# Score stage of a typed graph layer: where the angles and the one-hot rows are made

### What does this kernel compute?

```python
N, E, H, TD, PROJ, DK = 6250, 200000, 4, 32, 192, 56
K, Q, V = (typed_linear(x, W, b, node_type) for W, b in ((Wk, bk), (Wq, bq), (Wv, bv)))
e0, e1, e2 = (cos(log(edge_attr[:, c] + 1.0)[:, None] * w_time + b_time) for c in range(3))

def edge_msgs(Kn, Qn, Vn, ek, eq):
    k = concatenate([Kn, ek], axis=1).reshape(-1, H, DK)
    q = concatenate([Qn, eq], axis=1).reshape(-1, H, DK)
    att = einsum('ehd,ed->eh', k, q.sum(axis=1)) / sqrt(DK)
    v = concatenate([Vn, ek], axis=1).reshape(-1, H, DK)
    return att, v

att, v = edge_msgs(K[row], Q[col], V[row], e1, e2)
att_i, v_i = edge_msgs(K[col], Q[row], V[col], e2, e1)
# softmax of att over edges with one col (att_i: one row), weighted sum of v and e0 per node,
# a typed linear layer, a residual and two layer norms
```

### Which lines change?

TensorE no longer transposes one-hots, transposes logarithms or multiplies out angles. The lowest digit of each edge's owner (a number below 128) is cast to bf16 as before, stored to DRAM by SyncE (`lows_d`, 128 x 8 for a step), and read back with all 1,024 numbers to each of the 128 partitions (256 KB in SBUF). ScalarE turns them into transposed one-hots: the absolute value of the digit less the partition's number, then 1 less that, cut at zero. VectorE makes the angles from the records in SBUF: a multiplication by the frequencies, an addition of the phases, the rounding to whole turns and the subtraction, all four over 128 x 768. `angle_table`, which built a block-diagonal matrix by 34 small DMAs, gives way to `angle_factors`, with two. The PSUM banks that are freed give the owners' rows four banks instead of three. The three logarithms are stored in another order, and a column `k.minus` holds the partitions' negated numbers.

```diff
--- before.py
+++ after.py
@@ -137,7 +139,8 @@
         @block.vector
         def _(dve):
             link, _ = chain(dve, s_dve)
-            dve.wait_ge(s_pool, 3)
+            dve.wait_ge(s_pool, 4)
+            link(nc.vector.tensor_scalar(k.minus[:], pid[:], -1.0, None, ALU.mult))
             link(nc.vector.tensor_copy(k.ident_b[:], k.ident[:]))
             link(nc.vector.tensor_copy(k.ramp[:], ramp_i[:]))
             link(nc.vector.tensor_copy(k.ramp16[:], bc(k.ramp[:], 2, 16)))
...
@@ -818,35 +822,25 @@
                 pool.wait_ge(s_scat[par], (NG // 2) * 16 * SG)
-def angle_table(nc, k, S, s, w_time, b_time, blk):
-
-
-    G, TD, REC = S.G, S.TD, S.REC
-    F3 = 3 * TD
-    wb = s.sb("wb", [1, 2 * TD])
-    bq = s.sb("bq", [1, F3])
-    s_w, s_dve, s_blk = s.sem("w"), s.sem("dve"), s.sem("blk")
+def angle_factors(nc, S, s, w_time, b_time, fac):
+
+
+    TD = S.TD
+    wb = s.sb("wb", [P, 2, TD])
+    s_w, s_dve = s.sem("w"), s.sem("dve")
     block = s.ctx.enter_context(nc.Block())
     @block.sync
     def _(sp):
-        sp.dma_start(wb[:, 0:TD], w_time.unsqueeze(0)).then_inc(s_w, 16)
-        sp.dma_start(wb[:, TD:2 * TD], b_time.unsqueeze(0)).then_inc(s_w, 16)
-        sp.wait_ge(s_blk, 1)
-        for t in range(G):
-            r = t * REC
-            for word, col in ((0, 1), (1, 2), (2, 0)):
-                sp.dma_start(blk[r + word:r + word + 1, t * F3 + col * TD:t * F3 + (col + 1) * TD], wb[:, 0:TD]).then_inc(s_w, 16)
-            sp.dma_start(blk[r + S.ONE:r + S.ONE + 1, t * F3:(t + 1) * F3], bq[:]).then_inc(s_w, 16)
-        sp.wait_ge(s_w, 32 + 64 * G)
+        sp.dma_start(wb[:, 0, :], bc(w_time, 0, P)).then_inc(s_w, 16)
+        sp.dma_start(wb[:, 1, :], bc(b_time, 0, P)).then_inc(s_w, 16)
     @block.vector
     def _(dve):
         link, _ = chain(dve, s_dve)
-        link(nc.vector.memset(blk[:], 0.0))
         dve.wait_ge(s_w, 32)
-        link(nc.vector.tensor_scalar(wb[:, 0:2 * TD], wb[:, 0:2 * TD], 1.0 / (2 * math.pi), None, ALU.mult))
-        nc.vector.tensor_scalar(bq[:].rearrange("p (a b) -> p a b", a=3), bc(wb[:, TD:2 * TD], 1, 3), 0.25, None, ALU.add).then_inc(s_blk, 1)
+        link(nc.vector.tensor_scalar(fac[:, 0, :], wb[:, 0, :], 1.0 / (2 * math.pi), None, ALU.mult))
+        link(nc.vector.tensor_scalar(fac[:, 1, :], wb[:, 1, :], 1.0 / (2 * math.pi), 0.25, ALU.mult, ALU.add))
 def ring(j, size):
...
@@ -891,19 +885,16 @@
         at = [s.sb(f"at{n}", [P, G, H + 1]) for n in range(2)]
         of = [s.sb(f"of{n}", [P, G], I32) for n in range(R)]
         lob = [s.sb(f"lob{n}", [P, G], BF16) for n in range(2)]
-        oh = s.sb("oh", [P, P, G], BF16)
+        near = s.sb("near", [P, P, G], BF16)
         ohT = [s.sb(f"ohT{n}", [P, G, P]) for n in range(2)]
-        logT = k.below[0:G * REC, :]
+        turns = s.sb("turns", [P, G, F3])
         frac = s.sb("frac", [P, G, F3])
-        pG = [s.pb(f"pG{n}") for n in range(3)]
+        pG = [s.pb(f"pG{n}") for n in range(NB)]
         pQ = [s.pb(f"pQ{n}", [P, G, DK]) for n in range(2)]
-        pO = s.pb("pO", [P, G, P], BF16)
-        pX = s.pb("pX")
-        pU = [pX[:, 0:XT].rearrange("p (t f) -> p t f", f=F3), s.pb("pU", [P, HG, F3])[:]]
-        (s_tab, s_oh, s_ot, s_otc, s_gat, s_ev, s_own, s_att, s_dve, s_sco, s_clr, s_turn, s_lob, s_of, s_lt, s_ltc, s_sin, s_sinv, s_q) = [
-            s.sem(n) for n in ("tab", "oh", "ot", "otc", "gat", "ev", "own", "att", "dve", "sco", "clr", "turn", "lob", "of",
-                               "lt", "ltc", "sin", "sinv", "q")]
-        s_u, s_tu, s_fr, s_as = [[s.sem(f"{n}{h}") for h in range(2)] for n in ("u", "tu", "fr", "as")]
+        (s_tab, s_near, s_far, s_otc, s_gat, s_ev, s_own, s_att, s_dve, s_sco, s_clr, s_turn, s_lob, s_of, s_fr, s_sin, s_sinv, s_q) = [
+            s.sem(n) for n in ("tab", "near", "far", "otc", "gat", "ev", "own", "att", "dve", "sco", "clr", "turn", "lob", "of",
+                               "fr", "sin", "sinv", "q")]
+        s_as, s_low = [[s.sem(f"{n}{h}") for h in range(2)] for n in ("as", "low")]
         s_row, s_v, s_mid, s_fwd = [[s.sem(f"{n}{h}") for h in range(R)] for n in ("row", "v", "mid", "fwd")]
         s_rec = [s.sem(f"rec{h}") for h in range(4)]
         block = ctx.enter_context(nc.Block())
...
@@ -924,8 +915,22 @@
                 q = ring(j, 4)
                 sp.dma_start(rec[q][:], recs_v[:, bass.ds(n * G, G), :]).then_inc(s_rec[q], 16)
+            def store_lows(n, j):
+                h = ring(j, 2)
+                sp.wait_ge(s_lob, n + 1)
+                sp.dma_start(lows_d[bass.ds(n * P, P), :], lob[h][:]).then_inc(s_low[h], 16)
+
+            def load_lows(n, i, j):
+                sp.wait_ge(s_otc, n)
+                sp.wait_ge(s_low[ring(j, 2)], 16 * (turn_of(i, j, 2, PER) + 1))
+                sp.dma_start(near[:].rearrange("p e t -> p (e t)"), bc(lows_d[bass.ds(n * P, P), :].rearrange("p t -> (p t)"), 0, P)).then_inc(s_near, 16)
+
             for n in range(4):
                 records(n, n)
+            for n in range(3):
+                store_lows(n, n)
+                if n < 2:
+                    load_lows(n, 0, n)
             for a, b, c in ((0, PROJ, 0), (S.KW, S.TW, PROJ)):
                 if NO > 1:
                     sp.dma_start(tab[:, 0:NO - 1, c:c + b - a],
...
@@ -937,9 +942,14 @@
                 h, q = ring(j, 2), ring(j, R)
                 if left >= 4:
                     sp.wait_ge(s_own, n + 1)
+                    sp.wait_ge(s_fr, n + 1)
                     records(n + 4, j + 4)
+                if left >= 2:
+                    load_lows(n + 2, i, j + 2)
                 sp.wait_ge(s_sinv, n + 1)
                 sp.dma_start(spill[:, bass.ds(n * G, G), :], row[q][:, :, 0:2 * TD + PROJ]).then_inc(s_v[q], 16)
+                if left >= 3:
+                    store_lows(n + 3, j + 3)
                 sp.wait_ge(s_att, n + 1)
                 sp.dma_start(runs[:, bass.ds(n * G, G), :], at[h][:]).then_inc(s_as[h], 16)
                 sp.wait_ge(s_sco, n + 1)
...
@@ -988,7 +998,7 @@
             def lows(n, i, j):
                 q = ring(j, 4)
                 act.wait_ge(s_rec[q], 16 * (turn_of(i, j, 4, PER) + 1))
-                act.wait_ge(s_oh, n - 1 if not isinstance(n, int) else max(n - 1, 0))
+                act.wait_ge(s_low[ring(j, 2)], 16 * turn_of(i, j, 2, PER))
                 nc.scalar.activation(lob[ring(j, 2)][:], rec[q][:, :, S.LO], ACT.Copy).then_inc(s_lob, 1)
             def sources(n, i, j):
...
@@ -1005,38 +1015,32 @@
                 nc.scalar.activation(pb[r][:, :, S.SC + H:S.SC + H + 1], rec[q][:, :, S.SRC:S.SRC + 1], ACT.Copy)
                 nc.scalar.activation(at[h][:, :, H:H + 1], rec[q][:, :, S.OWN:S.OWN + 1], ACT.Copy).then_inc(s_own, 1)
-            def whole_turns(n):
-                act.wait_ge(s_sinv, n)
-                for u in range(2):
-                    act.wait_ge(s_u[u], n + 1)
-                    act.wait_ge(s_fr[u], n)
-                    nc.scalar.activation(frac[:, u * HG:(u + 1) * HG, :], pU[u], ACT.Copy, bias=MAGIC).then_inc(s_tu[u], 1)
-
             def gathered(n, j):
                 h, q = ring(j, 2), ring(j, R)
                 act.wait_ge(s_sco, n - 1 if not isinstance(n, int) else max(n - 1, 0))
                 for t in range(G):
                     act.wait_ge(s_gat, n * G + t + 1)
-                    nc.scalar.activation(pb[q][:, t, 0:PROJ], pG[t % 3][:, 0:PROJ], ACT.Copy)
-                    nc.scalar.activation(kc[h][:, t, 0:DK + PROJ], pG[t % 3][:, PROJ:GW], ACT.Copy).then_inc(s_ev, 1)
+                    nc.scalar.activation(pb[q][:, t, 0:PROJ], pG[t % NB][:, 0:PROJ], ACT.Copy)
+                    nc.scalar.activation(kc[h][:, t, 0:DK + PROJ], pG[t % NB][:, PROJ:GW], ACT.Copy).then_inc(s_ev, 1)
             def queries(n, j):
                 act.wait_ge(s_ev, (n + 1) * G)
                 act.wait_ge(s_att, n)
                 nc.scalar.activation(pQ[0][:], kc[ring(j, 2)][:, :, 0:DK], ACT.Copy).then_inc(s_q, 1)
-            def transposed(n, j):
-                act.wait_ge(s_ot, n + 1)
+            def one_hots_of(n, j):
+                act.wait_ge(s_near, 16 * (n + 1))
+                act.wait_ge(s_otc, n)
+                nc.scalar.activation(near[:], near[:], ACT.Abs, bias=k.minus[:]).then_inc(s_far, 1)
                 if not (isinstance(n, int) and n < 2):
                     act.wait_ge(s_gat, (n - 1) * G)
-                nc.scalar.activation(ohT[ring(j, 2)][:], pO[:], ACT.Copy).then_inc(s_otc, 1)
-                act.wait_ge(s_lt, n + 1)
-                nc.scalar.activation(logT, pX[0:G * REC, XT:XT + P], ACT.Copy).then_inc(s_ltc, 1)
+                act.wait_ge(s_far, n + 1)
+                nc.scalar.activation(ohT[ring(j, 2)][:], near[:].rearrange("p e t -> p t e"), ACT.Relu, bias=1.0, scale=-1.0).then_inc(s_otc, 1)
             def cosines(n, i, j):
                 h, q = ring(j, 2), ring(j, R)
                 r = row[q]
-                act.wait_ge(s_fr[1], n + 1)
```

(84 more changed lines are left out.)

### Where does the old version spend its time?

How to read it: one execution, slowest core, us unless ns; L and a number is a source line. 1 busy time by engine, 2 the same in 40 slices (tenths; PEclk the granted TensorE clock), 3 DMA queues, 4 the chain that set the end, 5 groups by cost and what they waited for, 6 DMA issues and landing times. The chain is left out here.

```text
span 8985.0 us, 129743 instructions
## 1 busy us (share of the span) xinstructions
PE 5957.9 (66%) x30544; PEld 3856.0 (43%) x30545; DVE 6466.1 (72%) x13966; ACT 4499.1 (50%) x13471; POOL 5713.7 (64%) x5544
## 2 busy tenths in 40 slices
PE   4796666666664676666776667741777771399947
PEld 2684444444442333333333333321555551277724
DVE  2798999999995677777777777755666662688844
ACT  0003444444442566666666666632666661399923
POOL 6505777777776677777777777756777772133324
PEclk7655555555555888888888888875999996699965
DMA  4203000000001888888888888886999999588841
GB/s 164 77 0 123 3 3 3 3 3 3 3 3 43 262 283 281 280 281 281 281 281 282 282 282 283 282 225 207 393 389 389 388 387 83 160 280 280 279 161 51
DMA packets 1375394, 1740.24 MB, mean 194 GB/s; under 512 B 411295, under 2 KB 1178253, under 8 KB 1374829
## 3 DMA queue, kind: packets, MB, share of 16 engines
q1 hardware_dynamic: 873758, 827.37, 29.9%
q0 software_dynamic: 255392, 657.59, 23.3%
q10 hardware_dynamic: 246064, 253.61, 8.2%
HBM read 1092.74 MB, written 683.17 MB: 198 GB/s over the span
## 5 line engine op out<-in xcount | busy, mean ns | idle before, releaser
L813 POOL DMA_INDIRECT recs<-place_rec,place_addr x1568 | 1609.4, 1026 | 865.0 <-issue 515.4
L1106 PE MATMUL exch_pG<-exch_tab,exch_ohT 128*128 x3328 | 1670.3, 656 | 653.2 <-ACT exch_kc L1021 634.4
L965 POOL DMA_INDIRECT exch_row<-table,exch_of x1664 | 1677.9, 1008 | 557.6 <-issue 510.4
L1523 PE MATMUL sum_pS<-sum_row,sum_oh 128*128 128x260 f32 x6656 | 1639.9, 403 | 369.4 <-DVE edge_acc L1571 335.8
L1523 PEld LDWEIGHTS sum_pS<-sum_row,sum_oh 128*128 128x128 f32 x6656 | 1287.3, 198 | 721.6 <-DVE edge_acc L1571 408.6
L1106 PEld LDWEIGHTS exch_pG<-exch_tab,exch_ohT 128*128 128x128 f32 x3328 | 738.4, 233 | 1555.0 <-issue 1554.9
L1176 POOL DMA_INDIRECT bys<-sum_pb x960 | 941.5, 981 | 339.0 <-issue 282.7
L1539 ACT ACTIVATE sum_off<-kept_ramp,sum_neg 128x128 f32<-128x128 f32 x3328 | 1014.4, 387 | 0.0
L704 PE MATMUL place_pB<-place_rows,sort_sel 64*128 64x512 bf16 x784 | 464.5, 593 | 656.9 <-DVE place_junk L776 656.9
L776 DVE SCALAR_TENSOR_TENSOR place_junk<-place_pB,place_own_g,sort_tri 128x128 bf16<-128x128 f32 x3136 | 879.4, 346 | 15.7 <-issue 15.7
L1176 POOL DMA_INDIRECT bys<-exch_pb x624 | 659.5, 1057 | 252.6 <-issue 168.3
(11 more groups left out here) (279 smaller groups left out, 11458.8 us busy)
## 6 DMA issues: line engine op xcount, KB each, us to landing
spill<-exch_row SPq DMA_DIRECT2D x208, 1024.0 KB, 5.1
sum_row<-bys SPq DMA_DIRECT2D x208, 1024.0 KB
sum_row<-spill ACTq DMA_DIRECT2D x206, 1024.0 KB
mid<-exch_pb SPq DMA_DIRECT2D x208, 660.0 KB
sum_pb<-mid SPq DMA_DIRECT2D x192, 660.0 KB
exch_row<-table,exch_of POOLq DMA_INDIRECT x1664
recs<-place_rec,place_addr POOLq DMA_INDIRECT x1568
bys<-sum_pb POOLq DMA_INDIRECT x960
```

The lines of the kernel that those rows point to most:

```text
L813: nc.gpsimd.indirect_dma_start(recs, bass.IndirectOffsetOnAxis(addr[:, par, 0, t:t + 1], 0), rec[:, par, t, :], None, bounds_check=last_sl ...
L965: nc.gpsimd.indirect_dma_start(row[q][:, t, TD:TD + S.TW], None, table, bass.IndirectOffsetOnAxis(of[q][:, t:t + 1], 0), bounds_check=last ...
L1106: nc.tensor.matmul(pG[t % 3][:, 0:GW], ohT[ring(j, 2)][:, t, :], flat[:, bass.ds(tiles[t] * GW, GW)], start=True, stop=True).then_inc(s_ga ...
L1523: last = nc.tensor.matmul(pS[j % SETS * HG + t // 2][:, 0:AW], oh[h][:, t, :], row[j][:, t, :], start=(t % 2 == 0), stop=(t % 2 == 1))
```

### How fast was the old version?

| what | us |
| --- | --- |
| three runs | 8993.90 (median), 8983.78, 8996.99 |
| the profiled execution | 8987.06 |
| its span | 8985.0 |
| busy in it: PE, DVE, ACT, POOL | 5957.9, 6466.1, 4499.1, 5713.7 |
| first and last start of a row fetch of the score stage | 2894.6, 5975.6 |

### Did it help?

Run time went up by 0.9%.

The changed kernel takes 9067.12 us (median of seven runs, 9058.49 to 9075.22) against 8985.02 us (eight runs of the kernel before). The ratio is 1.009, with a 95% interval of 1.0078 to 1.0101: 0.9% slower. The profiled execution has a span of 9061.3 us, 76 us more than before.

A forecast was written before the change was run, and what follows sets the result against it. The prediction took GpSimd's issuing of indirect DMAs to bound the score stage, so only the start would change: 8994 - 20 + 8 - 3 = 8979 us, with 8955 to 9018 holding it 8 times in 10.

The forecast's parts named there:

- GpSimd's issue of eight indirect row fetches and three scatters: Score stage: GpSimd's issuing of indirect DMAs was said to bound it, filling the whole 1,600 us, 14.6 us a step.
- neither VectorE (83% busy after) nor ScalarE (69%) becomes the limit: Score-stage step: VectorE was forecast at 11.8 us, below 14.6; ScalarE would give up 2.2 us and take on about 2.1.
- The prices: Added work per score-stage step: four VectorE passes of 768 elements about 3.1 us, two ScalarE passes of 1,024 about 2.1.
- the start of the stage: Before the score steps: 20 us saved at the angle table, about 8 lost to SyncE's digits, 3 saved by angle matmuls.
- a step of eight fetches takes 14.6 us, whatever the other engines do: Score stage: GpSimd's fetches, scatters and gaps alone were said to set each step's 14.6 us.
- the 208 steps therefore keep their 3,045 us: Score stage: since the other engines stay below GpSimd's step, the steps' total of 3,045 us was forecast unchanged.
- The way to a slower time that the prediction named: Score stage: digits' 256 KB and 128 tiny writes saturate DMA engines; step 15.0 us, kernel about 9055; any slower time 0.17.

### Why was the prediction wrong?

The prediction said 8979 us with 8955 to 9018 as its range; the kernel took 9067.12 us, outside and on the other side of the 8985 us of the kernel before (the sum began from 8994, the median of the first three runs).

- Right: GpSimd's issue of eight indirect row fetches and three scatters sets the length of a step of the score stage. It fills 1,600 of 1,600 us in both kernels, and all of the steps' change of 0.421 us is found in its own instructions (eight fetches longer by 0.607 us, three scatters shorter by 0.182).
- Right: neither VectorE (83% busy after) nor ScalarE (69%) becomes the limit. The prices were low, though: the four VectorE passes that now make the angles take 0.96 + 0.96 + 0.56 + 0.96 = 3.4 us, not 3.1 (the rate that the prediction took, 1,792 elements in 2.02 us, gives 3.5 for them, so this was a slip of arithmetic), and ScalarE's two passes over 1,024 elements 1.15 + 2.03 = 3.2 us, not 2.1. That cost nothing, as the kernel with the turns (the tile of angles, counted in turns) and the frequencies kept in PSUM shows: it has more VectorE work still and takes 8945.7 us.
- Nearly right: the start of the stage. Expected was 15 us less; measured 13 (20 saved at the constants, 10 lost to the digits' stores and loads, 4 saved before the first matmul for owners' rows).
- Wrong: the step "a step of eight fetches takes 14.6 us, whatever the other engines do", and with it "the 208 steps therefore keep their 3,045 us" (208 times 14.6 is 3,037; the forecast does not hang on the difference). It compared the busy time of VectorE with the step of GpSimd, and took the 1.008 us of a fetch for a constant. A fetch is not independent of what VectorE does: the step grew from 14.602 to 15.023 us, 88 us over 208 steps. **The main cause of the slower time is that a fetch which GpSimd starts while VectorE runs a pass with two inputs in SBUF, or the fast rounding pass from SBUF to SBUF, is held until the pass ends.** In the changed kernel fetches grew from 1.008 to 1.085 us on average and up to 1.84 us; with the same four passes, the same DMA traffic a step and only the operands moved to PSUM (the turns and the frequencies) the fetch was 1.008 us again and the kernel took 8945.7 us, 121 us less than the changed kernel and 0.46% less than the one before (interval 0.29% to 0.63%). It was the place of the operands and not the amount of VectorE's work: in that kernel the passes take 3.8 us a step, not 3.4.
- Both kinds of pass do it. With only the frequencies and phases in PSUM, which cures the first two passes (the multiplication and the addition) and leaves the rounding pass and the subtraction, the kernel took 8993.4 us; with only the turns in PSUM, which leaves the first pass alone with two inputs in SBUF, 8976.6 us.
- The way to a slower time that the prediction named, DMA engines saturated by the digits, came near the time (9055 us) by luck: its reason was wrong. With the digits' traffic cut to 2 KB a step the kernel took 9077.3 us, as slow as with all of it; and with all of the digits' traffic, but the turns and frequencies in PSUM, the faster kernel moved 304 GB/s where the slow one moved 292.

The Trainium skill, "SBUF — State Buffer", section "SBUF: two separate sides", states that VectorE and GpSimd share one pair of SBUF ports, an exclusive lock that a VectorE operation takes in a two-port mode or with two inputs in SBUF, and that the loser waits until the other ends. This case's traces agree on the waiting: in the changed kernel the fetches that a pass holds end 0.87 to 0.94 us after it. They do not bear out that each side blocks the other for its whole instruction: a fetch already running when the first pass starts takes 1.04 us, and that pass its usual 0.96. Against a pass with two inputs the wait sits at the beginning of the fetch. Against the rounding pass there is a second moment: in the kernel with only the frequencies and phases in PSUM, a fetch that had run for 0.5 to 0.8 us made that pass up to 0.82 us long, not 0.56, so there GpSimd held VectorE, though not for its whole instruction either. The same page of the Trainium skill says that two SBUF inputs matter only against a GpSimd operation that reads SBUF; a fetch reads its row numbers there, which fits, but no run here takes the reading away.

Where did the gain under the kernel before come from, once turns and frequencies were in PSUM? TensorE's first matmul for owners' rows starts 14 us earlier. A step was 14.602 us and is 14.415. In the kernel before, the first of a step's three scatters of score rows took 1.188 us on average, against 1.023 here, and its trace shows it beside VectorE's compare for the one-hots:

```profile
5382.80 0.68 DVE L1133 TENSOR_TENSOR exch_oh<-exch_lob,kept_ramp 128x1024 bf16<-128x1024 bf16 x1
...
5382.91 1.47 POOL L1176 DMA_INDIRECT bys<-exch_pb  x1 [0.30 <-issue]
```

The compare is a pass of 0.69 us with two bf16 inputs in SBUF, and the 68 DMAs that start 0.05 to 0.3 us into it take 1.29 to 1.53 us. The three scatters lost 0.189 us a step, the whole difference of the steps. That the compare was the reason is read from the trace; it was not tried alone. The change took this one pass away, for 0.19 us a step, while it brought in four others, for 0.61 (15.023 - 14.415). Over 208 steps the 0.187 us make 39 us, of a median that fell by 44; in the profiled executions the irregular first and last steps gave some 20 us back, and behind the stage there are 13 us less, for which no run shows a reason.

### What carries over to other kernels?

Where GpSimd's indirect DMAs set the pace, VectorE's operands are part of their price: an operation with two inputs in SBUF, or a fast one from SBUF to SBUF with a single input, costs GpSimd what is left of it when the next DMA starts, here 0.6 us a step from 3.4 us of passes. Placing one input of each in PSUM removed that, although VectorE's work became longer. Before putting work on an engine "with slack", look in the timeline for instructions of the bound engine whose length varies (before the change the row fetches of this stage took 0.994 to 1.389 us and its scatters 0.971 to 1.546), and at what runs beside the long ones.

### What did the runs show of the hardware that was not expected?

- A row fetch on GpSimd is 1.00 us beside a VectorE pass of 2.02 us with an input in PSUM, and 1.73 us on average when it starts 0.05 to 0.20 us into a pass of 0.96 us with both in SBUF.
- The float32 pass with a constant over 128 x 768 took 560 ns from SBUF to SBUF and 957 ns with its input in PSUM; the kernel with the slower one (and with the frequencies in PSUM) was the faster kernel.
- The fast pass and a fetch hold each other by turns: a fetch that starts 0.1 to 0.2 us into the pass takes 1.23 to 1.33 us, and a pass that starts 0.5 to 0.8 us into a fetch takes up to 0.82 us.
- The busy share of the DMA engines did not follow what they moved: it read 0.90 at 292 GB/s, 0.90 at 273 and 0.92 at 304.
- ScalarE's pass that reads bf16 with a stride of eight elements took 2.03 us for 128 x 1,024, one over the same tile in order 1.15 us. The two differ in function and in the type written too (float32 and bf16), so how much of it is the stride was not shown.
